# Last stage of a two-layer graph attention kernel: loads per slot, relu(-y) on ScalarE, stores from two queues

### What does this kernel compute?

```python
def _L1_gnn_ref(node_features, adjacency_matrix, W_w, W_b, a_w, a_b):
    ...
    attn = jax.nn.softmax(scores, axis=-1)
    h_agg = jnp.einsum('hij,jhd->ihd', attn, h_heads)
    h_out = h_agg.reshape(n, OUT_C)
    h_out = h_out + node_features
    return jax.nn.elu(h_out)

h = jnp.maximum(_layernorm(x, axis=-1), 0.0)
x = x + _L1_gnn_ref(h, adj, L1_gnn_W_w, L1_gnn_W_b, L1_gnn_a_w, L1_gnn_a_b)
```

### What does the change do?

The buffers are laid out so that h and x of slot s lie in adjacency slot s, and y and e of slot s in mask slot s. The first four pieces' loads each wait for the last use of their own slot instead of the end of the loop. DVE's pass min(y, 0) is gone: ScalarE forms relu(-y) and then exp(-relu(-y)). DVE adds max(y, 0) to x while ScalarE works, and then the exponential minus 1. SyncE issues two of the four stores of a piece and ScalarE the other two. The load of h for a later piece now waits for the sum of its slot, and those of x and y for the slot's last operation. The normalisation stays on DVE between pieces 1 and 2.

```diff
@@ -180,10 +180,10 @@
         NF = NB // FB
         FS = 4
         r = Region(0, 2 * SLOTS * GJ1 * CW // 4, work)
-        fin_y = [r.take(f32, FB, D) for _ in range(FS)]
-        fin_h = [r.take(f32, FB, D) for _ in range(FS)]
-        fin_x = [r.take(f32, FB, D) for _ in range(FS)]
-        fin_e = [r.take(f32, FB, D) for _ in range(FS)]
+        fin_hx = [[r.take(f32, FB, D) for _ in range(2)] for _ in range(FS)]
+        fin_h, fin_x = zip(*fin_hx)
+        fin_ye = [[r.take(f32, FB, D) for _ in range(2)] for _ in range(FS)]
+        fin_y, fin_e = zip(*fin_ye)
 
         bank = [ctx.enter_context(nc.psum_tensor(f"bank{i}", [P, 512], f32)) for i in range(8)]
 
@@ -1217,74 +1217,101 @@
             return src.rearrange("p (i c t) d -> c p i (t d)", i=IB, t=PAIR)[t]
 
 
+        LAST1 = NR * SPAN
+
+        def fin_store(eng, t, bands):
+            for g in bands:
+                eng.dma_start(outq[t, g], pairs(fin_e[t % FS][band(g), :, :])).then_inc(out_stored[t % FS], 16)
+
         def fin_sync():
-            def load(t):
-                s = t % FS
-                if t >= FS:
-                    sync.wait_ge(fin_done, t - FS + 1)
-                for dst, src in ((fin_h, h1_dram), (fin_x, x1_dram)):
-                    sync.dma_start(pairs(dst[s]), part(src, t)).then_inc(fin_in[s], 16)
-
+            def load_h(t):
+                sync.dma_start(pairs(fin_h[t % FS]), part(h1_dram, t)).then_inc(fin_in[t % FS], 16)
+
+            def load_x(t):
+                sync.dma_start(pairs(fin_x[t % FS]), part(x1_dram, t)).then_inc(fin_in[t % FS], 16)
+
+            def load_agg(t):
                 if t < KEPT:
                     sync.wait_ge(agg_stored, 16 * ((t + 1) * FB // IW + ((t + 1) * FB % IW > 0)))
-                    sync.dma_start(pairs(fin_y[s]), part(agg_dram, t)).then_inc(fin_in[s], 16)
-
-            def store(t):
+                    sync.dma_start(pairs(fin_y[t % FS]), part(agg_dram, t)).then_inc(fin_in[t % FS], 16)
+
+            for s in range(FS):
+                sync.wait_ge(adj_free, LAST1 + s + 1)
+                sync.wait_ge(mask_ready, LAST1 - SLOTS + s + 1)
+                load_h(s)
+                load_x(s)
+                if s > 0:
+                    sync.wait_ge(masks_free, LAST1 + s)
+                    load_agg(s - 1)
+            sync.wait_ge(masks_free, LAST1 + FS)
+            load_agg(FS - 1)
+            for t in range(NF):
+                if t + FS < NF:
+                    sync.wait_ge(fin_sum, t + 1)
+                    load_h(t + FS)
                 sync.wait_ge(fin_done, t + 1)
-                for g in range(PG):
-                    sync.dma_start(outq[t, g], pairs(fin_e[t % FS][band(g), :, :])).then_inc(out_stored[t % FS], 16)
-
-
-            sync.wait_ge(masks_free, SLOTS + NR * SPAN)
-            for t in range(NF):
-                load(t)
-                if t >= FS - 1:
-                    store(t - FS + 1)
-            for t in range(NF - FS + 1, NF):
-                store(t)
+                if t + FS < NF:
+                    load_x(t + FS)
+                    load_agg(t + FS)
+                fin_store(sync, t, (0, 1))
             for s in range(FS):
                 sync.wait_ge(out_stored[s], 16 * PG * NF // FS)
 
         def fin_dve():
-            def first(t):
+            def strips(v):
+                return v.rearrange("p (i t) d -> p i t d", t=PAIR)
+
+            def add_h(t):
                 s = t % FS
                 dve.wait_ge(fin_in[s], sum(48 if u < KEPT else 32 for u in range(s, t + 1, FS)))
-                def strips(v):
-                    return v.rearrange("p (i t) d -> p i t d", t=PAIR)
-
+                if t < FS:
+                    dve.wait_ge(masks_free, LAST1 + s + 1)
                 agg = strips(fin_y[s])
                 if t >= KEPT:
                     agg = acc_num.rearrange("p (i c t) h d -> p c i t (h d)", c=WIDE // PAIR, t=PAIR)[:, t - KEPT]
 
                 nc.vector.scalar_tensor_tensor(out=strips(fin_y[s]), in0=strips(fin_h[s]), scalar=0.0, in1=agg,
                                                op0=ALU.max, op1=ALU.add).then_inc(fin_sum, 1)
+
+            def add_x(t):
+                s = t % FS
                 dve.wait_ge(fin_sum, t + 1)
-                nc.vector.tensor_scalar(fin_h[s], fin_y[s], 0.0, None, ALU.min).then_inc(fin_low, 1)
-
-            def second(t):
+                nc.vector.scalar_tensor_tensor(out=fin_x[s], in0=fin_y[s], scalar=0.0, in1=fin_x[s],
+                                               op0=ALU.max, op1=ALU.add).then_inc(fin_two, 1)
+
+            def add_exp(t):
                 s = t % FS
+                dve.wait_ge(fin_two, t + 1)
                 dve.wait_ge(fin_exp, t + 1)
-                nc.vector.scalar_tensor_tensor(out=fin_y[s], in0=fin_y[s], scalar=0.0, in1=fin_e[s],
-                                               op0=ALU.max, op1=ALU.add).then_inc(fin_two, 1)
-                dve.wait_ge(fin_two, t + 1)
-                nc.vector.scalar_tensor_tensor(out=fin_e[s], in0=fin_y[s], scalar=-1.0, in1=fin_x[s],
+                nc.vector.scalar_tensor_tensor(out=fin_e[s], in0=fin_e[s], scalar=-1.0, in1=fin_x[s],
                                                op0=ALU.add, op1=ALU.add).then_inc(fin_done, 1)
 
             for t in range(NF + 1):
                 if t == 2:
                     normalise1(NR - 1)
+                if t == KEPT:
                     dve.wait_ge(agg_ready, NR)
                 if t < NF:
-                    first(t)
+                    add_h(t)
                 if t >= 1:
-                    second(t - 1)
+                    add_exp(t - 1)
+                if t < NF:
+                    add_x(t)
 
         def fin_act():
             for t in range(NF):
+                s = t % FS
+                act.wait_ge(fin_sum, t + 1)
+                if t >= FS:
+                    act.wait_ge(out_stored[s], 16 * PG * (t // FS))
+                nc.scalar.activation(fin_e[s], fin_y[s], ACT.Relu, scale=-1.0).then_inc(fin_low, 1)
                 act.wait_ge(fin_low, t + 1)
-                if t >= FS:
-                    act.wait_ge(out_stored[t % FS], 16 * PG * (t // FS))
-                nc.scalar.activation(fin_e[t % FS], fin_h[t % FS], ACT.Exp).then_inc(fin_exp, 1)
+                nc.scalar.activation(fin_e[s], fin_e[s], ACT.Exp, scale=-1.0).then_inc(fin_exp, 1)
+                if t >= 1:
+                    act.wait_ge(fin_done, t)
+                    fin_store(act, t - 1, (2, 3))
+            act.wait_ge(fin_done, NF)
+            fin_store(act, NF - 1, (2, 3))
 
 
         @block.sync
```

### What did one profiled run look like?

How to read it: one execution, slowest core, us unless ns; L and a number is a source line. 1 busy time by engine, 2 the same in 40 slices (tenths; PEclk the granted TensorE clock), 3 DMA queues, 4 the chain that set the end, 5 groups by cost and what they waited for, 6 DMA issues and landing times.

```text
span 4187.9 us, 128665 instructions
## 1 busy us (share of the span) xinstructions
PE 3793.7 (91%) x53730; PEld 3358.1 (80%) x53730; DVE 3739.4 (89%) x3767; ACT 3600.8 (86%) x3361; POOL 844.0 (20%) x1042
## 2 busy tenths in 40 slices
PE   4599999999999996389999999999899999999994
PEld 2599999999999995278888788888788887788883
DVE  7877777777677777999999999999999999999998
ACT  4777777777777874599999999999999999999994
POOL 3154555555545554000000000000000000000000
PEclk8799999999999998699999999999999999999997
DMA  2878778878887883267777777777677777777776
GB/s 50 85 96 106 107 98 106 105 105 100 108 102 102 104 105 99 68 222 244 261 244 253 233 242 256 249 256 246 227 253 249 256 246 244 238 250 255 247 246 214
DMA packets 454807, 762.03 MB, mean 182 GB/s; under 512 B 18444, under 2 KB 170894, under 8 KB 441934
## 3 DMA queue, kind: packets, MB, share of 16 engines
q1 hardware_dynamic: 306764, 664.32, 47.9%
q0 software_dynamic: 139232, 78.40, 24.1%
q10 hardware_dynamic: 8226, 10.95, 1.1%
HBM read 871.76 MB, written 83.17 MB: 228 GB/s over the span
## 4 chain that ended last, share of the span: by engine, by line
PE 36%; ACT 19%; DVE 13%; issue 13%; POOL 11%; DMA 7%; SPq 1%; DVEq 0%; ACTq 0%; POOLq 0%
ACT work L980 19%; PE bank L843 15%; PE bank L1149 14%; PE bank L1142 6%; DMA work<-in_adj 5%; DVE work L1011 2%; DVE work L998 2%; POOL work L682 2%; POOL rec L913 1%; POOL w L904 1%; DVE work L447 1%; POOL work L902 1%; POOL work L903 1%; DVE Xt L466 1%; DVE work L462 1%
## 5 line engine op out<-in xcount | busy, mean ns | idle before, releaser
L980 ACT ACTIVATE work<-work,s_all 128x2048 int8<-128x2048 f32 x1216 | 2305.2, 1996 | 32.0 <-PE bank L1149 30.7
L1149 PEld LDWEIGHTS bank<-Xt,work 128*128 128x128 fp8e4 x32768 | 1536.1, 97 | 185.0 <-issue 117.6
L1149 PE MATMUL bank<-Xt,work 128*128 128x102 bf16 x32768 | 1574.1, 208 | 72.3 <-DVE work L1011 71.2
L843 PE MATMUL bank<-Xt,work 128*128 128x195 bf16 x16384 | 1437.8, 248 | 76.7 <-DVE work L785 57.9
L843 PEld LDWEIGHTS bank<-Xt,work 128*128 128x128 fp8e4 x16384 | 1414.1, 98 | 100.4 <-issue 98.2
L1011 DVE TENSOR_TENSOR work<-work 128x2048 int32<-128x2048 int32 x512 | 1166.4, 2278 | 9.4 <-ACT work L980 9.0
L998 DVE TENSOR_SCALAR work<-work,s_all 128x2048 fp8e4<-128x2048 f32 x832 | 1036.6, 1277 | 1.6 <-PE bank L1149 1.2
L1142 PE MATMUL bank<-Xt,work 128*128 128x408 bf16 x4096 | 831.3, 344 | 50.7 <-PEq L1126 36.4
L693 ACT ACTIVATE work<-work,s_all 128x512 int8<-128x512 f32 x896 | 561.6, 714 | 115.0 <-PE bank L843 114.6
L693 ACT ACTIVATE work<-Xt,s_all 128x512 int8<-128x512 f32 x896 | 561.4, 714 | 111.9 <-PE bank L843 110.3
L1142 PEld LDWEIGHTS bank<-Xt,work 128*128 128x128 fp8e4 x4096 | 367.8, 96 | 317.6 <-issue 56.0
(11 more groups left out here) (111 smaller groups left out, 1457.6 us busy)
## 6 DMA issues: line engine op xcount, KB each, us to landing
work<-adjT SPq DMA_DIRECT2D x512, 1024.0 KB, 5.4
work<-in_adj POOLq DMA_DIRECT2D x256, 256.0 KB, 14.0
adjT<-work SPq DMA_DIRECT2D x64, 1024.0 KB, 5.0
work<-s_rows SPq DMA_DIRECT2D x32, 1024.0 KB, 8.2
work<-x_dram SPq DMA_DIRECT2D x16, 512.0 KB, 7.0
Xt<-s_rows ACTq DMA_DIRECT2D x8, 512.0 KB, 5.1
work<-s_rows ACTq DMA_DIRECT2D x8, 512.0 KB, 5.2
x_in<-in_x POOLq DMA_DIRECT2D x64, 64.0 KB, 21.9
```

The source lines that it names most:

```text
L843: last = nc.tensor.matmul(bank[n][:, t * PARTS * K0:(t + 1) * PARTS * K0], m[k % SLOTS][:, h, j // PAIR, i * P:(i + 1) * P, j % PAIR], X0[ ...
L980: last = nc.scalar.activation(mask8[k % SLOTS][:, :, j // PAIR, :, j % PAIR].bitcast(i8), s1, ACT.Sign, bias=s2_all[:, k * GJ1 + j, h:h + 1])
L1149: last = nc.tensor.matmul(acc[:, n * M1:(n + 1) * M1], mask8[k % SLOTS][:, i % WIDE, j // PAIR, i // WIDE * P:(i // WIDE + 1) * P, j % PAI ...
```

### What were the times without the change?

| | us |
|---|---|
| median of three runs | 4191.48 (4189.28 to 4191.92) |
| profiled execution | 4189.58 |
| its span | 4187.9 |
| stretch 4040.0 to 4125.9: PE, DVE, ACT busy | 84.15, 81.16, 77.63 of 85.90 |
| last stage, 4125.9 to 4187.9: PE, DVE, ACT busy | 0.00, 46.28, 8.45 of 62.00 |
| the same, what the DMA engines moved | 254 GB/s, busy share 0.82 |

### Did it help?

The edit hardly moved the run time (-0.36%).

The changed kernel takes 4177.57 us in the median (4171.91 to 4180.77), the kernel before 4192.79 us (4189.28 to 4197.31), each of nine runs. The ratio is 0.9964, with a 95% interval of 0.9956 to 0.9972: 15.2 us less. The profiled execution has a span of 4174.7 us instead of 4187.9.

The account below looks back on a forecast made before the run. DVE was taken to set the last stage's pace, with gaps waiting for loads. Load waits of 8.9 us and a pass of 5.5 us saved, less 3 us given back, left 11.5 us of gain: 4180 us, range 4176 to 4185.

Parts of the forecast that it names:

- Load waits: Last stage, before DVE's first passes: loads issued about 16 us earlier, so 8.9 us of DVE idle time nearly falls away.
- One DVE pass less: Last stage, on DVE: removing the pass min(y, 0) takes 5.5 us off the path.
- ScalarE's second pass and late reloads: Last stage: ScalarE's some 3.5 us a piece and reloads with about 8.6 us to land give back 3 us for both.
- Two queues at the end: Tail behind DVE's last pass: stores issued from two queues may take about 1 us off.
- The way to a slower kernel: Eight pieces: ScalarE's waits and issues, or late loads of pieces 4 to 7, add 2 us each; about 4193 us.

### Why was the prediction right, and where it was off?

The forecast was a gain of 11.5 us, to 4180 us with a range of 4176 to 4185; measured were 15.2 us, to 4177.57. Time and direction held; the gain was a third larger than forecast, since two terms of the sum were mis-sized. The sum was 8.9 + 5.5 - 3 = 11.4 us, with 1 us for the end of the tail named but not counted.

I compare by the tail, from the end of DVE's last pass of the main loop's sums to the end of the span: 58.3 us before, 42.4 after. The main cause of the gain is that DVE is the pace of this stage, and the change takes 15.5 us from it: 8.7 us of waiting for loads and 6.8 us of passes. With the first loads put back behind the main loop the tail rose from 42.4 to 49.0 us, with min(y, 0) put back on DVE to 47.8, and with all stores put back on SyncE only to 43.8. The three rises add up to 13.4 of the 15.9 us; what makes up the rest was not put back alone. Early loads alone, on the kernel before, took 7.6 us off it. That the transfers set the pace is ruled out: with the first loads put back, all of them went through in 52.6 us from the first load to the end, against 62.0 us in the kernel before and 61.9 in the changed one.

- Load waits: forecast was that 8.9 us nearly fall away. They fell to 0.2 us. This term was right, and so was the reason: the first load left 19.6 us ahead of the end of DVE's last pass of the main loop's sums instead of 3.7, so 15.9 us earlier, while TensorE still worked; about 16 were forecast. With early loads alone, on the kernel before, a wait of 1.54 us stayed at a later piece, whose loads were issued behind four stores. In the changed kernel, which issues the loads of x and y ahead of the stores, it is gone; that this order is the reason is likely, but was not tested alone.
- One DVE pass less: forecast was 5.5 us, the busy time of the removed passes. A piece became 0.85 us shorter, 6.8 us over eight pieces. The step mis-sized here is to take only the busy time of a pass, 0.69 us. In the kernel before it took 0.61 us from its start to the next one's, but two passes of a piece waited for the result of the pass just ahead and started 1.25 and 1.26 us after it, while passes with another one between start 1.13 to 1.14 us apart. The change takes both waits away, one with the pass, the other because in a steady piece no two sums of the same piece follow each other directly any more. With the pass put back alone a piece took 4.13 us and the tail rose by 5.4 us, so the new order of the sums accounts for the other 0.13 us a piece, about 1.0 us over eight.
- ScalarE's second pass and late reloads: 3 us were given back for both, and 0.2 us were. The forecast added two passes and two store issues on ScalarE to 3.5 us a piece. In the trace the issues (0.88 us for two) lie inside the exponential, so ScalarE needs some 2.15 us of the 3.41 and waits 1.26 us a piece; even one after the other, two passes of 1.06 us and the issues would be 3.0 us, below the 3.41. The reload was judged closely: the last one took 8.06 us, against room for seven DVE passes, forecast at 8.6 us and some 8.0 at 1.14 us a pass, and DVE waited 0.17 us.
- Two queues at the end: about 1 us was forecast behind DVE's last pass, 0.26 us came (4.07 to 3.81).
- The way to a slower kernel, 2 us or more on every piece from ScalarE or late loads, did not come: late loads cost 0.17 us in all.

The Trainium skill's page "ScalarE: Activation LUTs", section "Rules for kernel authors", says to put relu and min on VectorE and not on ScalarE, as VectorE is up to about three times as fast per element in bf16. In fp32 the rows agree on which engine is faster for a single pass (0.69 us for min on DVE, 1.06 us for relu on ScalarE), and yet the move paid 5.4 us, since ScalarE had the time to spare. The Trainium skill's page "DMA: Bandwidth & Descriptors", section "Issuing engines are not separate DMA queues", says that issuing from several engines saves only the issuing time, usually small beside the transfer. The runs agree: two stores took 0.88 us to issue, a load up to 8.06 us from issue to use, and taking the second queue away cost 1.4 us in a tail of 42.4, too little for the times of the two kernels to be told apart.

### What carries over to other kernels?

Where a stage after a loop reuses the loop's buffers, lay its tiles out slot by slot and let each load wait for its own slot: here, with four slots, the first loads went out in the loop's last 16 us (from 4112.78; TensorE's last step ends at 4128.62), and the loop kept its 4.33 us a step. In a short stage find the engine that is busy throughout and count each pass on it from start to start, with the waits on the pass just ahead, and not by its busy time. Here ScalarE, slower at such a pass but waiting for DVE, took one from it for nothing, since its own passes, 2.15 us a piece, stayed below the cadence of 3.41.

### What did the runs show of the hardware that was not expected?

ScalarE's two DMA issues ran from 4154.65 to 4155.53 while its exponential ran from 4154.61 to 4155.67: in this order, issuing stores took no time from its arithmetic, and the exponential is as long (1.06 us) in the run in which SyncE issues all stores. DVE's scalar_tensor_tensor passes over 1024 fp32 columns have records of 1.22 us, but start 1.13 to 1.14 us apart where the next one need not wait for the result; where it must, the distance is 1.25 to 1.26 us.
